# One product of ones for both sets of sums from six blocks up, and a guard taken from the shift

## What was changed

From six blocks up, one product of ones gives pivot, norm and all panel sums, where n is 8 or n times w is at most 256; it stands behind the products of the first block column, or of the second where n times w is over 448. Elsewhere from six blocks up (n = 7 or 6 with n times w over 256) the two products keep their places, and from five blocks down both stay in front. `part` and `cpart` become one tile `part_c`. On VectorE `guard_pair`, which took a maximum with `zero`, goes; a second operation beside the one for `sn` forms `sn_safe` = `sn` + `zero`, from which the second element of `pair` is made. From six blocks up `correct` now stands in front of `shift_of`, and `sum_correction` in front of `pivot_of_v`, and at six blocks `gs` and `xg` are formed before the wait for the matrix product. From five blocks down the order behind `second_of_pair` is new.

```diff
+        def together(n, w):
+            return n > C_FIRST and (n == NB or n * w <= 256)
+
+        def place(n, w):
+            return 1 if n * w > 448 else 0
...
+                                c_ps = banks[:, 4, 2:2 * w + 2] if together(n, w) else banks[:, 1, 0:2 * w]
+                                if not together(n, w):
+                                    apart += 1
 
                                 def correct():
-                                    dve.wait_ge(c_ready, t + 1)
+                                    if not together(n, w):
+                                        dve.wait_ge(c_ready, apart)
                                     TT(prod2[:, B, :, 0:w], VW[:, B, 0:w].rearrange("p b (o n) -> p b o n", o=1).to_broadcast([P, n, 2, w]),
-                                       c_ps[:, 0:2 * w].rearrange("p (q o n) -> p q o n", q=1, o=2).to_broadcast([P, n, 2, w]), ALU.mult).then_inc(vw_read, 1)
+                                       c_ps.rearrange("p (q o n) -> p q o n", q=1, o=2).to_broadcast([P, n, 2, w]), ALU.mult).then_inc(vw_read, 1)
 
...
                                 def shift_of(has_pair):
                                     ch.reach(has_pair)
                                     TT(sn[:, :], half[:, :], pair[:, 0:1], ALU.mult).then_inc(sn_ready, 1)
+                                    return ch.done(STT(out=sn_safe[:, :], in0=half[:, :], scalar=pair[:, 0:1], in1=zero[:, :], op0=ALU.mult, op1=ALU.add))
 
                                 def pivot_of_v():
                                     dve.wait_ge(sn_ready, t + 1)
                                     STT(out=v[:, kb:kb + 1], in0=unit, scalar=sn[:, 0:1], in1=x[:, kb:kb + 1], op0=ALU.mult, op1=ALU.add).then_inc(v_ready, 1)
 
-                                def second_of_pair():
-                                    return ch.done(STT(out=pair[:, 1:2], in0=sn[:, :], scalar=al_ps, in1=sn[:, :], op0=ALU.add, op1=ALU.mult))
-
-                                def guard_pair(has_pair):
-                                    ch.reach(has_pair)
-                                    TS(pair[:, :], pair[:, :], zero[:, 0:1], None, ALU.max).then_inc(g_ready, 1)
+                                def second_of_pair(has_safe):
+                                    ch.reach(has_safe)
+                                    STT(out=pair[:, 1:2], in0=sn_safe[:, :], scalar=al_ps, in1=sn_safe[:, :], op0=ALU.add, op1=ALU.mult).then_inc(g_ready, 1)
 
...
-                                def scale_gs():
+                                def scale_gs(with_column):
+                                    if with_column:
+                                        dve.wait_ge(column_ready, 3 * t + 2)
                                     return ch.done(STT(out=gs[:, :], in0=rec[:, 0:1], scalar=g, in1=half[:, :], op0=ALU.mult, op1=ALU.mult))
 
...
-                                def finish_y():
-                                    dve.wait_ge(column_ready, 3 * t + 2)
-                                    ch.step(STT(out=rax[:, B], in0=ax[:, B], scalar=r[:, 0:1], in1=zc[:, B], op0=ALU.mult, op1=ALU.subtract))
+                                def scale_ax(has_r):
+                                    ch.reach(has_r)
+                                    return ch.done(STT(out=rax[:, B], in0=ax[:, B], scalar=r[:, 0:1], in1=zc[:, B], op0=ALU.mult, op1=ALU.subtract))
+
+                                def mask_y(has_rax):
+                                    ch.reach(has_rax)
                                     return ch.done(TT(y[:, B], rax[:, B], below, ALU.mult))
 
...
                                     split_rest(has_split)
                                     has_pair = from_root()
                                     correct()
-                                    shift_of(has_pair)
+                                    has_safe = shift_of(has_pair)
                                     sum_correction()
                                     pivot_of_v()
-                                    has_pair = second_of_pair()
+                                    second_of_pair(has_safe)
                                     dve.wait_ge(av_ready, t + 1)
                                     has_summed = sum_av()
-                                    guard_pair(has_pair)
+                                    reciprocals()
                                     finish_ax(has_summed)
-                                    reciprocals()
+                                    has_r = scale_r()
                                     dot_ax()
-                                    scale_r()
-                                    scale_xg(scale_gs())
-                                    has_y = finish_y()
+                                    has_gs = scale_gs(True)
+                                    has_rax = scale_ax(has_r)
+                                    scale_xg(has_gs)
+                                    has_y = mask_y(has_rax)
+                                    dve.wait_ge(f_ready, t + 1)
                                     ch.reach(has_y)
-                                    dve.wait_ge(f_ready, t + 1)
                                     next_x().then_inc(x_new, 1)
                                     next_begun().then_inc(begun_x, 1)
                                 else:
-                                    dve.wait_ge(x_new, t + 1)
-                                    dve.wait_ge(begun_x, t + 1)
                                     split_rest(split_x())
                                     panel_products()
-                                    shift_of(from_root())
+                                    dve.wait_ge(w_done, t + 1)
+                                    has_pair = from_root()
+                                    correct()
+                                    has_safe = shift_of(has_pair)
+                                    sum_correction()
                                     pivot_of_v()
-                                    guard_pair(second_of_pair())
-                                    dve.wait_ge(w_done, t + 1)
-                                    correct()
+                                    second_of_pair(has_safe)
                                     reciprocals()
-                                    sum_correction()
                                     has_r = scale_r()
                                     if n <= WHOLE_DOT:
+                                        scale_xg(scale_gs(False))
                                         dve.wait_ge(av_ready, t + 1)
                                         finish_ax(sum_av())
                                         dot_ax()
-                                        scale_xg(scale_gs())
-                                        has_y = finish_y()
+                                        dve.wait_ge(column_ready, 3 * t + 2)
+                                        has_y = mask_y(scale_ax(has_r))
...
+                                def all_sums():
+                                    pe.wait_ge(norm_ready, t + 1)
+                                    pe.wait_ge(row_ready, t + 1)
+                                    pe.wait_ge(cpart_ready, t + 1)
+                                    nc.tensor.matmul(banks[:, 4, 0:2 * w + 2], ones[:, :], part_c[:, 0:2 * w + 2], start=True, stop=True).then_inc(sum_ready, 1)
 
...
                                     product_parts(t, bo)
-                                    if n > C_FIRST and bo == kb:
+                                    if together(n, w):
+                                        if bo == kb + place(n, w):
+                                            all_sums()
+                                    elif n > C_FIRST and bo == kb:
                                         sums()
-                                    if n > C_FIRST and bo == kb + 1:
+                                    elif n > C_FIRST and bo == kb + 1:
                                         panel_sums()
```

More of the change, by code:

```diff
@@ L97, in tridiagonalize @@
         prod2 = sb("prod2", [P, NB, 2, 2 * PW])
-        cpart, minus_below, scol = sb("cpart", [P, 2, 2 * PW]), sb("minus_below", [P, NB]), sb("scol", [P, NB])
+        part_c, minus_below, scol = sb("part_c", [P, 4 * PW + 2]), sb("minus_below", [P, NB]), sb("scol", [P, NB])
         corr = sb("corr", [P, NB, 2])
@@ L104, in tridiagonalize @@
             "x", "x_rest", "v", "y", "summed", "ax", "column", "zc", "rax", "u", "xg", "av_twice", "below_r", "corr_r", "known", "junk", "junk2"))
-        part, pair, rec = sb("part", [P, 2]), sb("pair", [P, 2]), sb("rec", [P, 2])
-        root, rinv, sgn, half, sn, zero, r, gs, minus_2a, minus_gg, minus_g, pivot_sn, pivot_u, pivot_c, partial, dots, dots2, tiny = (sb(n, [P, 1]) for n in (
-            "root", "rinv", "sgn", "half", "sn", "zero", "r", "gs", "minus_2a", "minus_gg", "minus_g", "pivot_sn", "pivot_u", "pivot_c", "partial", "dots", "dots2", "tiny"))
+        part = part_c[:, 0:2]
+        pair, rec = sb("pair", [P, 2]), sb("rec", [P, 2])
```

(34 more changed lines are left out.)

## The program it belongs to

```python
deg = jnp.sum(A, axis=0) + jnp.sum(A, axis=1) - jnp.diagonal(A)
d_inv_sqrt = jnp.where(deg > 0, jax.lax.rsqrt(deg), 0.0)
L_norm = d_inv_sqrt[:, None] * (jnp.diag(deg) - A) * d_inv_sqrt[None, :]
_, U = jnp.linalg.eigh(L_norm)
agg = jnp.einsum('mn,bnd->bmd', U.T, features)
h = jax.nn.relu(agg @ W1 + b1)
return jnp.einsum('nm,bmd->bnd', U, h @ W2 + b2)
```

## Where the time went without the edit

| | before |
| --- | --- |
| median of 3 runs | 10095.3 us (10094.04 to 10118.25) |
| profiled execution, time | 10085.93 us |
| profiled execution, span | 10084.1 us |
| granted TensorE clock, mean | 0.55 |
| PE busy | 5919.7 us (59%) |
| DVE busy | 7637.3 us (76%) |
| ACT busy | 2853.4 us (28%) |
| POOL busy | 3498.2 us (35%) |

### Its profile

One profiled execution on the slowest core, in us unless ns is written; L12 is line 12 of the kernel. 1 busy time (PEld: TensorE's weight loads), 2 busy tenths in 40 slices (PEclk: granted clock), 3 DMA queues, 4 the chain that ended last, 5 costly groups with the idle time before them and its releaser, 6 DMA issues. The chain is left out here.

```text
span 10084.1 us, 264375 instructions
## 1 busy us (share of the span) xinstructions
PE 5919.7 (59%) x90802; PEld 4968.5 (49%) x90802; DVE 7637.3 (76%) x39530; ACT 2853.4 (28%) x11797; POOL 3498.2 (35%) x14586
## 2 busy tenths in 40 slices
PE   5889888888777777777666665520000000027866
PEld 5778877777777676666555554410000000014433
DVE  6777777778888888888888888878888888963022
ACT  2222232223333322333333333312223334500100
POOL 2333444443333333444444455521113235600000
PEclk5555555555555555555555555555555555569988
DMA  0000000000000000000000000000000000000000
GB/s 23 1 1 1 1 1 1 1 1 1 1 1 1 1 1 1 1 1 1 1 1 1 1 1 1 1 3 1 0 0 0 0 0 0 0 10 0 19 17 17
DMA packets 103507, 30.07 MB, mean 3 GB/s; under 512 B 81587, under 2 KB 99763, under 8 KB 102838
## 3 DMA queue, kind: packets, MB, share of 16 engines
q1 hardware_dynamic: 102838, 23.96, 1.1%
HBM read 17.31 MB, written 6.64 MB: 2 GB/s over the span
## 5 line engine op out<-in xcount | busy, mean ns | idle before, releaser
L467 PEld LDWEIGHTS banks<-xe,parts 128*128 128x128 bf16 x78336 | 2424.3, 106 | 282.7 <-DVE xe L222 226.1
L467 PE MATMUL banks<-xe,parts 128*128 128x3 bf16 x78336 | 2382.0, 167 | 193.2 <-DVE xe L222 156.3
L473 PE MATMUL banks<-dots,ones 128*128 128x1 f32 x2048 | 600.5, 362 | 902.4 <-DVE dots L145 902.4
L473 PEld LDWEIGHTS banks<-dots,ones 128*128 128x128 f32 x2048 | 513.1, 311 | 989.9 <-DVE dots L145 989.9
L1419 PE MATMUL row<-ident,key 128*128 128x128 f32 x48 | 11.8, 428 | 1528.7 <-DVEq L1345 1528.7
L560 POOL TENSOR_TENSOR pivot_sn<-ident,sn 128x1 f32<-128x1 f32 x1024 | 194.3, 190 | 1758.0 <-DVE sn L252 1758.0
L1419 PEld LDWEIGHTS row<-ident,key 128*128 128x128 f32 x48 | 9.4, 223 | 1533.3 <-DVEq L1345 1533.3
L462 PE MATMUL banks<-dots,ones 128*128 128x1 f32 x2048 | 600.8, 362 | 257.7 <-POOL dots L594 155.2
L488 PE MATMUL banks<-cpart,ones 128*128 128x32 f32 (+3 forms) x2048 | 706.8, 446 | 49.6 <-DVE cpart L230 42.5
L1650 POOL TENSOR_TENSOR B<-B 128x256 f32<-128x256 f32 (+2 forms) x252 | 303.7, 1205 | 1101.2 <-ACT B L1635 1101.2
L462 PEld LDWEIGHTS banks<-dots,ones 128*128 128x128 f32 x2048 | 513.4, 311 | 345.1 <-POOL dots L594 227.7
(11 more groups left out here) (638 smaller groups left out, 15760.0 us busy)
## 6 DMA issues: line engine op xcount, KB each, us to landing
B<-in_adj_dram SPq DMA_DIRECT2D x2, 4096.0 KB, 13.6
B<-in_x_dram SPq DMA_DIRECT2D x8, 512.0 KB, 7.3
out_dram<-B SPq DMA_DIRECT2D x8, 512.0 KB, 6.4
colidx<-index_dram SPq DMA_DIRECT2D x1, 513.0 KB, 3.7
etab_all<-e_row SPq DMA_DIRECT2D x1, 512.5 KB, 3.4
tmp<-scr SPq DMA_DIRECT2D x1, 512.0 KB, 5.3
v_dram<-VW SPq DMA_DIRECT2D x16, 32.0 KB, 2.4
B<-v_dram SPq DMA_DIRECT2D x1, 512.0 KB, 3.6
```

Of the source, the lines that this page charges most:

```text
L467: last = nc.tensor.matmul(av[:, bo, 0:SPLIT], parts[:, k, bi, bo * P:(bo + 1) * P], xe[:, bi, :], start=(k == 0 and bi == kb), stop=(k == ...
L473: nc.tensor.matmul(f_ps, ones[:, :], dots[:, :], start=True, stop=True).then_inc(f_ready, 1)
```

## A guess before measuring

It took TensorE's load stream (eight blocks, w 16), DVE (six blocks) and the W-column cycle (three or fewer) as bounds; -12 + 45 + 20 = +53 us, a little off for overlap, gave 10140 us, range 10060 to 10200.

## On the chip

The edit hardly moved the run time (+0.34%).

The changed kernel takes 10132.8 us (median of 7 runs, 10124.7 to 10143.2) against 10094.8 before (7 runs, 10090.9 to 10118.3). The ratio is 1.0034, 95% interval 1.0022 to 1.0046: slower by 38 us, or 0.34%. The profiled execution took 10139.67 us, its span is 10137.8.

The account below looks back on a forecast made before the run.

Parts of the forecast that it names:

- +53 us in the steps: All Householder steps: the stage terms sum as -12 + 45 + 20 = +53 us, before a little off for overlap.
- Six blocks, forecast +45 us: Six blocks, DVE-bound: early correction stalls 0.3 us, `pair` to `summed` 2.57 to about 3.1; +50 us, less 5 at w 16.
- `sn_safe`, priced at 0.12 us: VectorE: the guard's 0.24 us goes at six blocks, but the safe shift adds 0.12 us.
- Eight blocks, forecast -8 us: Eight blocks: merging saves at w 16, less at 32 and 48; w 64 about 0.45 us worse; -8 us in all.
- priced at 0.4 us of the load stream: Eight blocks, w 16, TensorE's load stream: one product costs about 0.4 us, which merging saves.
- both large DVE operations follow a later root: Eight blocks, w 64: both large DVE operations follow a later root and become the limit, 0.45 us worse.
- Seven blocks, forecast -4 us: Seven blocks: a gain at w 16, a loss of 0.2 us a step at w 48 and 64; -4 us.
- Three blocks and fewer, forecast +40 us: Three blocks or fewer: DVE's wait for the W column makes a cycle through `ax` that gets 0.12 us; +40 us.
- The 367 waits: Three blocks or fewer: DVE already waits for the W column 367 times before the change.
- The second half of the sentence: Three blocks or fewer: the cycle through `ax` gets none of the gain from the 0.2 us shorter tail.
- Five and four blocks, forecast -20 us: Five and four blocks: safe shift adds 0.12 us to `ax`, the tail is 0.2 us shorter for x; -20 us.
- The way that was named to the other side: Shorter tail gives 0.1 us in all 640 small steps, six-block stall half as large: near 10040 us; faster 0.24, same 0.24.

## Looking back

### Why the prediction was right, and which of its steps were not

Forecast were 10140 us and slower; measured were 10132.8 us and a ratio of 1.0034 (1.0022 to 1.0046). The main cause is the order of VectorE at six blocks left. Of the 39.7 us that the steps lost, panel ends left out, 38.4 were lost there, and with `correct` back behind the second element of `pair` and `gs` and `xg` back behind the dot product, at six blocks alone, the kernel took 0.9977 of the time before (0.9967 to 0.9987), 0.57% less than the changed one. The forecast had +53 us in the steps. Its largest part, six blocks, was right in its mechanism and near in size; the others missed in both directions (eight and seven blocks came out 12.7 and 8.6 us above the forecast, three and fewer 29.3 below), so that the total came so near is in part luck. The figures below are sums of steps without panel ends.

**Six blocks, forecast +45 us: measured +38.4.** The forecast said that the correction, moved up, would wait for the panel product, and that `gs` and `xg` would lengthen the path from `pair` to `summed` from 2.57 to 3.1 us. It is 3.04 at w 48. The wait is 0.15 us at w 48 and 0.21 at 64, not 0.3: the time between `pair` and the sums is partly taken by `pair` itself (0.22 us). What the wait does not cost, the loss of filling does. The kernel before ran `sn`, `v`, the second element and the guard ahead of the correction (3207.01 to 3207.76), so that the panel product had ended by then (3207.17). Its two long operations stood between the guard, `rec` and `r`, each of which needs the one before, and covered their gaps. `sn_safe`, priced at 0.12 us, was mis-sized too: with the guard's change alone in the kernel before, the distance from `pair` to the correction fell from 1.00 to 0.75 us, as much as the guard had taken (0.25), so `sn_safe` cost nothing there, and the step at w 48 fell from 6.60 to 6.37. Put back alone, the correction's place gave 0.35 and 0.40 us at w 48 and 64, the place of `gs` and `xg` 0.22 at each.

**Eight blocks, forecast -8 us: measured +4.7.** One product of ones was priced at 0.4 us of the load stream; at w 16 the step fell by 0.46, and it stayed so with VectorE's old order from six blocks up, while with the guard alone changed it fell by nothing. Two terms were mis-sized. At w 32 and 48 the sum leaves 9.6 us of gain, but only w 32 gained (0.26 us a step; w 48 lost 0.02), and the sums of steps give 1.8. At w 64 the step got 0.45 us worse by forecast and 0.64 measured. With two products at eight blocks and w 64 alone, the step fell from 8.93 to 8.32 us, beside 8.29 before, and the root's first use came 1.63 us after the step's first matrix product, not 2.72. So the joined product with its late root is the cause (its place, its wait for the panel sums and its length were not told apart); the forecast's "both large DVE operations follow a later root" was right. The Trainium skill, TensorE: Matmul & The Clock Gate, section Weight-path perf modes, says that the fast weight load is on when there are 128 weights and their type is not fp32. The trace agrees with a difference of that kind, though no run here shows that this is its reason: before, at eight blocks and w 16, a batch of 144 bf16 loads takes 4.13 us, 0.029 each, while the two fp32 loads of one product of ones hold the stream for 0.24.

**Seven blocks, forecast -4 us: measured +4.6.** With 0.2 us lost in 64 steps, the forecast of -4 needs a gain of 0.53 us a step at w 16; it was 0.45. The loss at w 48 and 64 was 0.21 and 0.27, and with the correction behind again the steps there fell under those of before (6.99 and 7.45 against 7.16 and 7.63). At w 32, where the forecast named nothing, the step rose by 0.05 and undid a part of the 0.45 won at w 16.

**Three blocks and fewer, forecast +40 us: measured +10.7.** This step failed in size. The 367 waits that it rested on are those from 4500 us on, in the steps with four blocks too; with three and fewer there were 341 in 384 steps. It held that the cycle through `ax` and the W column would get the 0.12 us of `sn_safe` and none of the shorter tail. One step with one block left and w 48, kernel after and then before:

```profile
6468.47 0.15 DVE L265 TENSOR_TENSOR sn<-half,pair 128x1 f32<-128x1 f32 x1
6468.54 0.21 DVE L266 SCALAR_TENSOR_TENSOR sn_safe<-half,pair,zero 128x1 f32<-128x1 f32 x1
6468.67 0.25 DVE L252 TENSOR_REDUCE corr<-prod 128x2 f32<-128x96 f32 x1
...
6469.12 0.15 DVE L296 TENSOR_REDUCE summed<-banks 128x1 f32<-128x3 f32 x1
...
6469.31 0.15 DVE L300 TENSOR_TENSOR ax<-summed,corr 128x1 f32<-128x1 f32 x1
...
6470.40 0.23 DVE L315 SCALAR_TENSOR_TENSOR x<-xg,banks,y 128x1 f32<-128x1 f32 x1 [0.20 <-PE banks L490]
...
6472.05 0.16 DVE L230 TENSOR_TENSOR xe<-x_rest,xe 128x1 bf16<-128x1 f32 x1 [0.47 <-POOL VW L553]
```

```profile
6424.42 0.15 DVE L252 TENSOR_TENSOR sn<-half,pair 128x1 f32<-128x1 f32 x1
6424.54 0.25 DVE L239 TENSOR_REDUCE corr<-prod 128x2 f32<-128x96 f32 x1
...
6424.97 0.15 DVE L283 TENSOR_REDUCE summed<-banks 128x1 f32<-128x3 f32 x1
...
6425.22 0.16 DVE L287 TENSOR_TENSOR ax<-summed,corr 128x1 f32<-128x1 f32 x1
...
6426.49 0.29 DVE L299 SCALAR_TENSOR_TENSOR x<-xg,banks,y 128x1 f32<-128x1 f32 x1
...
6427.99 0.16 DVE L222 TENSOR_TENSOR xe<-x_rest,xe 128x1 bf16<-128x1 f32 x1 [0.35 <-POOL VW L527]
```

From `sn` to `corr` it is 0.20 us instead of 0.12, so `sn_safe` costs 0.08 of the 0.12, since it slips into time in which `corr` waited for the correction anyway. From `summed` to `ax` it is 0.19 instead of 0.25: the guard, which stood between them, is gone. What stays is 0.04 from `sn` to `ax` (at three and two blocks the median of this distance rose by 0.04), and the median step at three and two blocks rose by 0.04 to 0.06 for w up to 48. At one block the steps moved by 0.05 or less, and kernels whose code is the same there differ by as much, so nothing is read from that stage's steps. The second half of the sentence held for w up to 48. x comes 1.93 us after `sn` instead of 2.07, and the wait for W then grows from 0.35 to 0.47. With only the guard changed and the old tail, the steps at three and two blocks were those of the changed kernel within 0.02 us for w up to 48, and the wait for W was 132.7 us from 4500 us on instead of 204.0: the tail's gain is waited away. At w 64 it is not: the same kernel needed 5.15 us at three blocks, the kernel before 5.10 and the changed one 5.02, which the forecast had not split off.

**Five and four blocks, forecast -20 us: measured -18.6.** It was spread unlike the even gain that was forecast: mostly at w 48 and 64 (0.06 to 0.17 us a step); at four blocks and w 32 the step rose by 0.03. Before, VectorE waited for W in only 89 of these 256 steps, 25.8 us, so the shorter tail could count.

The way that was named to the other side, 0.1 us in all 640 small steps and half the stall, comes to about 10050 us by its own terms (10095 - 12 + 45 - 14 - 64) and not 10040. The stall was indeed about half as large (0.15 us at w 48). The gain in all small steps fails at the W cycle: with three and two blocks the steps got longer at every w but 64.

### What to carry to other kernels

An operation that waits for another engine belongs behind the small operations that are ready, not ahead of them; moving it up costs its wait and also the gaps that it used to fill. Of two products that can be joined, ask when the joined one can start: it has the latest input of both, and what needed only the early one is late too (0.46 us won a step where the stream of loads bound it, 0.61 lost where the root was needed). A gain on one of two nearly level cycles is worth little until the other is shortened, so look for the wait that grew.

### What the runs showed of the hardware

A VectorE operation on one column lasts 0.15 to 0.29 us in the rows shown, but an independent one can start 0.07 us after it (changed kernel, six blocks and w 48: `sn` at 2984.52, `sn_safe` at 2984.59) and one that needs its result about 0.20 to 0.29 us after (`pair` at 2985.51, `rec` at 2985.80 in the same step; `summed` to `ax` 0.20). So an operation more costs 0.07 to 0.13 us here, less where it fits into a gap, and one that must wait for the result before it about twice that. The Trainium skill, Perfetto Trace Analysis, section Optimizing Scalar/DVE Operations, says that an instruction's latency in the profile is about twice the engine's busy time, because the half in which the write is acknowledged overlaps with the next instruction. The trace agrees: `sn` lasts 0.15 us and `sn_safe` starts 0.07 after it.

The order of two waits ahead of one operation shows too. The next x waits for `y` (VectorE's own) and for the last scalar product (TensorE's). Before, `y` was waited for first; changed, the product is. Where `y` comes last, as here at six blocks and w 48, the start is 0.20 us behind `y` in the kernel before,

```profile
2961.60 0.17 DVE L296 TENSOR_TENSOR y<-rax,nmask 128x6 f32<-128x6 f32 x1
2961.80 0.24 DVE L302 SCALAR_TENSOR_TENSOR xe<-xg,banks,y 128x6 bf16<-128x6 f32 x1
```

and 0.27 us behind it with both orders put back at six blocks (2956.24 to 2956.51), a kernel which still has the waits of the changed kernel. Where the product comes last, x follows its end by 0.11 us before (eight blocks and w 64, 931.88 to 931.99), and by 0.05 us in the same place with the changed waits and two products there (918.26 to 918.31). In the code between `y` and x only the two waits are swapped, and the kernel with only the guard changed, which has the old waits, shows 0.20 too (2962.49 to 2962.69). But no run changed the waits alone, so that they are the cause is argued and not shown. It would be 0.07 of the 0.11 us by which the step at six blocks and w 48 is shorter with only the guard changed (6.37) than with both put back (6.48).
